# Zero-filling the expert slots in one run at the opening of the projection stage, and the key stack's ones at its end

## The diff under test

The eight transfers of zeros are taken out of the rounds and put in a loop of their own ahead of them, still one after the other, without the wait for the round's normalised tokens. The key stack's memset is moved behind the last round. GpSimd's queue is the only one touched.

```diff
         def _(pool):
 
-            nc.gpsimd.memset(m["k_stack"][PR:P], 1.0).then_inc(zeros_ready, 1)
-            pool.wait_ge(zeros_ready, 1)
-
-
             nc.gpsimd.memset(zeros, 0.0).then_inc(zeros_ready, 1)
             nc.gpsimd.iota(m["token_row"][:], [[2 * P, TILES], [1, 2]], base=0, channel_multiplier=2)
+            pool.wait_ge(zeros_ready, 1)
+            nc.gpsimd.iota(spare[:], [[P, MOE_TILES]], base=2 * B * T, channel_multiplier=1).then_inc(zeros_ready, 1)
             pool.wait_ge(zeros_ready, 2)
-            nc.gpsimd.iota(spare[:], [[P, MOE_TILES]], base=2 * B * T, channel_multiplier=1).then_inc(zeros_ready, 1)
-            pool.wait_ge(zeros_ready, 3)
+
+            for n in range(NSUP):
+                wait_alone(pool, zeroed, 16 * n, m["passed"])
+                nc.gpsimd.tensor_copy(zeros[:, :, C:].bitcast(U32),
+                                      spare[:, ZERO_TILES * n:ZERO_TILES * (n + 1)].rearrange("p (j o) -> p j o", o=1)).then_inc(spare_ready, 1)
+                wait_alone(pool, spare_ready, n + 1, m["passed"])
+                pool.dma_start(slots_dram.rearrange("(i j p) c -> p i j c", p=P, j=ZERO_TILES)[:, n:n + 1],
+                               zeros[:].rearrange("p (o j) c -> p o j c", o=1)).then_inc(zeroed, 16)
 
             def body(it, last):
                 for par in range(2):
                     n = 2 * it + par
-                    wait_alone(pool, zeroed, 16 * n, m["passed"])
-                    nc.gpsimd.tensor_copy(zeros[:, :, C:].bitcast(U32),
-                                          spare[:, bass.ds(ZERO_TILES * n, ZERO_TILES)].rearrange("p (j o) -> p j o", o=1)).then_inc(spare_ready, 1)
-                    wait_alone(pool, xn_ready, n + 1, m["passed"])
-                    wait_alone(pool, spare_ready, n + 1, m["passed"])
-                    pool.dma_start(slots_dram.rearrange("(i j p) c -> p i j c", p=P, j=ZERO_TILES)[:, bass.ds(n, 1)],
-                                   zeros[:].rearrange("p (o j) c -> p o j c", o=1)).then_inc(zeroed, 16)
                     wait(pool, stored[par], PARTS_STORED * it)
                     for u, (q, k) in enumerate(units):
                         wait_alone(pool, part1_ready, 4 * n + u + 1, m["passed"])
                         nc.gpsimd.tensor_tensor(part[:, par, 2, q, k], rest[:, par, q, k], part[:, par, 1, q, k],
                                                 ALU.subtract).then_inc(part2_ready, 1)
             rounds(pool, body)
+            pool.wait_ge(part2_ready, 4 * NSUP)
+            nc.gpsimd.memset(m["k_stack"][PR:P], 1.0).then_inc(zeros_ready, 1)
+            pool.wait_ge(zeros_ready, 3)
             pool.wait_ge(zeroed, 16 * NSUP)
```

## The computation

```python
xn = _layernorm(x, axis=-1)                       # x is (4, 1024, 256), float32
x = x + _L0_attn_ref(xn, Wq, bq, Wk, bk, Wv, bv, Wo, bo) + _L0_ffn_ref(xn, Wr, Wg, Wu, Wd)

# attention:  q, k, v = split_heads(xn @ W + b); softmax(causal(q k^T / 4)) v; @ Wo + bo
# experts:
router_logits = jnp.einsum('bsh,he->bse', xn, Wr)
topk_logits, selected = jax.lax.top_k(router_logits, 2)
router_probs = jax.nn.softmax(topk_logits, axis=-1)
for e in range(8):
    w_e = jnp.where(selected == e, router_probs, 0.0).sum(axis=-1, keepdims=True)
    g = jnp.clip(jax.nn.silu(xn @ Wg[e]), -7.0, 7.0)
    out = out + ((g * (xn @ Wu[e])) @ Wd[e]) * w_e
```

## The kernel as it stood

| what | value |
|---|---|
| profiled execution, its span | 1066.9 us |
| projection stage, from the first instruction after the barrier to GpSimd's first of the next stage | 16.5 to 143.0 us |
| first transposes on TensorE | 33.20 us |
| GpSimd's zero memset (L300) | 30.29 us, takes 2.06 us |
| eight transfers of zeros, issued by GpSimd | first at 33.97 us, last at 126.82 us, 9.47 MB |
| stores of parts | 12.6 MB, issued 50.1 to 141.1 us |
| DMA share in 50 to 75, 75 to 100, 100 to 125 us | 0.80, 0.79, 0.76 |
| TensorE busy in the same three | 20.09, 21.48, 21.29 us of 25 |
| granted clock in the same three | 0.93, 0.87, 0.93 |

### One profiled run, no edit

The page is one execution under the profiler, slowest core; times in us unless marked ns, Lnnn a source line. Parts: engine busy times, 40 slices in busy tenths (PEclk is TensorE's granted clock), DMA queues, the critical chain, the costliest instruction groups (busy, mean ns, idle before and its releaser), DMA issues. The chain is left out here.

```text
span 1066.9 us, 20922 instructions
## 1 busy us (share of the span) xinstructions
PE 850.4 (80%) x5586; PEld 501.1 (47%) x5587; DVE 635.2 (60%) x1062; ACT 533.5 (50%) x1278; POOL 368.9 (35%) x518
## 2 busy tenths in 40 slices
PE   0688803899998999998999999979199999993675
PEld 0577701333433433333343333332088888883564
DVE  4767553867776677765777777750544444441554
ACT  1344500166654756655665766657544544452443
POOL 5544510033321332123212332223035555553555
PEclk9989965599999999999999999998599999997666
DMA  6477828145532554335433555111613322332665
GB/s 183 132 258 251 283 87 126 35 79 101 101 52 53 100 101 63 68 74 101 68 73 63 100 100 85 37 51 51 216 47 100 106 94 94 99 99 95 186 212 172
DMA packets 90590, 117.16 MB, mean 110 GB/s; under 512 B 13968, under 2 KB 67472, under 8 KB 90512
## 3 DMA queue, kind: packets, MB, share of 16 engines
q1 hardware_dynamic: 77328, 84.63, 35.6%
q0 software_dynamic: 8960, 27.34, 7.4%
q10 hardware_dynamic: 4224, 4.19, 1.2%
HBM read 67.42 MB, written 48.30 MB: 108 GB/s over the span
## 5 line engine op out<-in xcount | busy, mean ns | idle before, releaser
L666 ACT ACTIVATE prob<-ps_s 128x512 f32<-128x512 f32 (+3 forms) x768 | 319.6, 502 | 223.3 <-PE ps_s L770 221.4
L686 DVE TENSOR_REDUCE neg_max<-ps_ring 128x1 f32<-128x640 f32 (+6 forms) x352 | 350.3, 1028 | 135.0 <-PE ps_ring L755 132.4
L751 PE MATMUL ps_ring<-k_stack,q_stack 96*128 96x512 bf16 (+3 forms) x768 | 204.2, 345 | 39.0 <-DMA k_stack<-parts_scratch 26.0
L770 PE MATMUL ps_s<-q_stack,k_stack 99*128 99x512 bf16 (+3 forms) x768 | 215.7, 338 | 14.7 <-issue 6.7
L636 POOL TENSOR_SCALAR_AFFINE_SELECT prob<-prob 128x512 f32<-128x512 f32 x128 | 80.7, 636 | 392.2 <-ACT prob L666 390.6
L784 PE MATMUL ps_o<-prob,v_ext 128*32 128x512 f32 (+3 forms) x1536 | 162.0, 502 | 17.9 <-POOL prob L636 17.7
L770 PEld LDWEIGHTS ps_s<-q_stack,k_stack 99*128 99x128 bf16 x768 | 66.1, 98 | 153.3 <-ACT prob L666 118.9
L751 PEld LDWEIGHTS ps_ring<-k_stack,q_stack 96*128 96x128 bf16 x768 | 72.8, 100 | 105.9 <-DVE neg_max L686 31.6
L755 PE MATMUL ps_ring<-mask_b,ident_b 128*128 128x128 bf16 x512 | 109.9, 230 | 0.0
L929 DVE TENSOR_TENSOR sh_lo<-ps_sh,sh_hi 128x256 fp32r<-128x256 f32 x72 | 30.6, 425 | 86.1 <-ACT sh_hi L884 86.1
L906 POOL DMA_INDIRECT y_scratch<-slot_out,slot_in x72 | 71.6, 994 | 27.4 <-issue 23.3
(11 more groups left out here) (147 smaller groups left out, 1353.8 us busy)
## 6 DMA issues: line engine op xcount, KB each, us to landing
parts_scratch<-part SPq DMA_DIRECT2D x96, 128.0 KB, 2.8
q_stack<-parts_scratch SPq DMA_DIRECT2D x96, 128.0 KB
k_stack<-parts_scratch SPq DMA_DIRECT2D x96, 128.0 KB
slots_scratch<-we_raw POOLq DMA_DIRECT2D x8, 1156.5 KB, 7.6
slot_in<-slots_scratch SPq DMA_DIRECT2D x72, 128.5 KB, 2.1
rows<-xn_scratch SPq DMA_DIRECT2D x32, 256.0 KB, 7.9
y_in<-y_scratch SPq DMA_DIRECT2D x32, 256.0 KB, 2.7
attn<-in_x SPq DMA_DIRECT2D x8, 512.0 KB, 4.4
```

The lines of the kernel that those rows point to most:

```text
L666: nc.scalar.activation(prob[:, s % P_SETS, h, :w], ps_s[:, score_bank(s, h), :w], ACT.Exp, scale=SCALE).then_inc(exp_done, 1)
L686: nc.vector.tensor_reduce(neg_max[:, gg % 2, h:h + heads, j], src, AX.X, ALU.max, negate=True).then_inc(ring_free, 1)
L751: nc.tensor.matmul(ps_ring[:, slot, at_:at_ + cw], q, k_stack[:PR, buf, h0 + hh, c:c + cw], start=True, stop=not diagonal)
L770: nc.tensor.matmul(ps_s[:, score_bank(s, h), :w], k_stack[:SR, g % STACKS, h, P * i:P * (i + 1)], q_stack[:SR, g % STACKS, h, first:first ...
```

## Measured

The kernel now needs 2.9% more time.

The changed kernel takes 1099.07 us (median of four runs, 1097.33 to 1101.04); the kernel before took 1068.48 us beside it. The ratio is 1.0286, with a 95% interval of 1.0266 to 1.0307: slower by 30.6 us. The profiled execution has a span of 1098.3 us against 1066.9 us.

What follows compares the result with a forecast made beforehand. The prediction took GpSimd, held by serial fill transfers and so delaying the third round, to bound the projection stage. 1067.8 us before, plus 29 us at the stage's end and 8 us for TensorE's clock, gave 1105 us, range 1090 to 1117 us.

Steps and rivals of the forecast that it cites:

- The gain of the opening: Projection stage's opening: without the 13.75 us key-stack fill there, the first tokens are ready about 11 us earlier.
- The cycle of the transfers: GpSimd's serial fill transfers: landing 7.6 us, then copy and issue, about 8.5 us a cycle; the eighth goes at about 80 us.
- The third round: Projection stage: third round starts near 94 us and its subtractions end near 101 us, against 75.8 us before.
- The catch-up of 2 or 3 us in the fourth round: Projection stage: the fourth round regains 2 or 3 us through work done ahead; last subtractions end near 157 us.
- The clock term of 8 us: TensorE, idle some 40 us, gets clock 0.50 and stays there through busy work; estimated cost 8 us.
- stage term: End of the projection stage: the next stage begins near 172 us instead of 143.0 us, 29 us later.
- The memset at the end: After the last subtractions, near 157 us, the key-stack fill of 13.75 us follows exposed, to 171 us.

## Review

### Why the prediction was right, and where it was off

**The main cause.** The eight transfers share one buffer whose last column is rewritten in between, so each waits for the landing of the one before. In the old place those waits lay under the rounds. Back to back at the opening they held GpSimd for 47.4 us, until 81.3 us; GpSimd then made the third parts of two rounds, and the third round, whose part buffers had to come free, waited 33.5 us on ScalarE. With the memset alone moved the kernel took 1069.61 us, the same as before; with the transfers moved as well 1099.07 us; with the transfers alone moved 1105.46 us. The trace places it exactly: against the kernel with only the memset moved, the third round's subtractions start 32.24 us later and the stage ends 32.25 us later. With the landing waits taken out, the same bytes issued in 8.3 us, it took 1077.35 us, so most of the loss is the waits. What that kernel still lost went with a wait for a store of tokens, 11.97 us, which was 2.72 us in the changed kernel.

**The gain of the opening** was forecast as about 11 us. For the first tokens it was: TensorE's wait fell from 33.2 to 22.2 us. During the old memset the first of four small VectorE operations alone took 9.79 us, from 20.60 to 30.39 us, and the memset ended at 30.24 us, while the statistics ahead of it ran undisturbed (1.41 us for four, both before and after). The Trainium skill, "SBUF — State Buffer", section "Who interferes with whom", says that VectorE and GpSimd share a pair of SBUF ports as an exclusive lock, held for the whole instruction, and names the tensor-scalar form among those that can want it. By that rule, the trace agrees: the operation is not slowed in proportion but released as the memset ends. The gain did not carry through, though. With the memset alone moved the last subtraction ended 6.4 us earlier, not 11: one wait of 3.70 us for a store of tokens (0.69 us before) came in on the way, and the rounds from the third on took 1.8 us more. In the changed kernel what VectorE and TensorE gained went into the third round's wait. What was left of the memset's move there is GpSimd's own earlier start.

**The cycle of the transfers**, forecast as 8.5 us with an eighth issue at about 80 us, held as a mean: 8.6 us and 80.27 us. The single cycles were 10.8 and 10.1 us while the loads of tokens ran beside them, then about 8, so a part of the match is two deviations that cancel. Worked out from the fixed 2.0 us plus bytes at 436 GB/s that the Trainium skill, "DMA: Bandwidth & Descriptors", section "Anatomy of one DMA — SWDGE (gpsimd) path", states, a transfer of 1156.5 KB would take an estimated 4.7 us. The trace does not agree: these landed 6.5 to 9.8 us after their issue, 7.1 us as the median, and that decides.

**The third round** was forecast to start near 94 us and to end its subtractions near 101 us; it was 92.97 and 99.90 us.

**The catch-up of 2 or 3 us in the fourth round failed.** It was to come from work done ahead while the third round waited. But TensorE had stopped at the same matmul of the third round, waiting for VectorE, at which it also waits in a running pipeline: 34.06 us in the changed kernel, 2.95 us with the memset alone moved, 2.17 us before. No more work lay ready after the long wait than after the short ones. The third round's subtractions end at 99.90 us and the fourth's at 113.66 us; from the one start to the other it is 13.73 us, against 13.75 us with the memset alone moved and 13.05 us before. Over the whole stretch from the third round's first subtraction to the last the changed kernel took 65.8 us and the kernel before 64.0 us, so the last subtraction ended at 161.2 us, not 157, and the next stage began at 176.2 us, not 172. Those 1.8 us are there with the memset alone moved too (65.8 us), so they come from neither the long idle time nor the moved transfers. The mean granted clock in the stretch was 0.92 before and 0.90 with the memset alone moved, but with four transfers ahead and four in the rounds it was 0.88 and the stretch took 64.5 us; what the 1.8 us come from stays open.

**The clock term of 8 us failed.** That the clock would be granted at 0.50 while TensorE idled, for a time forecast as 40 us and measured as 34.1 us, was right. The forecast took the clock's cost from the stretch behind this stage, where it stayed at 0.50 through busy work. Here it was back at 1.00 some 6 us after TensorE resumed. Until then matmuls of 264 columns followed each other every 0.22 us, against 0.12 us at full clock, but with the memset alone moved, where TensorE had idled 2.95 us, they did the same for the same 6 us, and the stretch up to the last subtraction was as long, 65.8 us. Against that kernel the long idle time cost nothing by way of the clock.

**The sum.** Forecast: 29 us at the stage's end and 8 us for the clock, 1105 us. Measured: 33.2 us at the stage's end and 1.8 us less behind it (922.1 us from there to the end against 923.9 us), 31.4 us in the span. The total came out 6 us too high: a stage term 4 us too small (no catch-up) and a clock term of 8 us that isn't there partly made up for each other. That the total came so near is in part luck.

**The memset at the end.** It was forecast to be exposed, and it is: from the last subtraction to the next stage 15.0 us pass, where the stores alone took 7.7 us before. In the old arrangement of the transfers those 7.3 us stand against 6.4 us gained, and the memset's move is a draw. Beside the moved transfers it is a gain: with them moved and the memset left in the opening GpSimd came free 11.9 us later, the stage ended 5.7 us later, and the kernel took 1105.46 us against 1099.07 us.

### What to carry to other kernels

Before transfers are moved together, look at what lay under the waits between them. A buffer that is rewritten for each transfer turns a batch into a chain of landings, and the engine that waits in that chain can do nothing else; count (transfers − 1) × (landing + rewrite + issue) against the time at which that engine is first needed. Where an in-order engine is a link in a pipeline with buffers two deep, the third round pays for its delay, less the slack that the buffers give: here GpSimd was 43.7 us late at its first subtraction and the third round 32.2 us, against the kernel with the memset alone moved. It does not come back, as the engines ahead have stopped where their own buffers stop them.

### What the runs showed of the hardware that was not expected

Packing the transfers closer is not free even if no engine waits for them: with all eight issued in 8.3 us, a 512 KB store of tokens from another queue took up to 24.3 us to land, against at most 8.0 us before, and the third round's tokens waited 11.97 us for it. How long TensorE had idled made no difference in these two cases: after 34.06 us and after 2.95 us of idle time its clock was at 0.50 as it resumed, and back at 1.00 some 6 us later in both (at 104.2 and 71.9 us). Behind this stage, in the kernel before, the clock was still at 0.50 in 175 to 210 us, with TensorE busy 8.76 us of the ten from 180 to 190 us.
